# Eight accumulating operations on VectorE pick the features, with the choice in PSUM

**Profiler page.** The page is one execution under the profiler, slowest core; times in us unless marked ns, Lnnn a source line. Parts: engine busy times, 40 slices in busy tenths (PEclk is TensorE's granted clock), DMA queues, the critical chain, the costliest instruction groups (busy, mean ns, idle before and its releaser), DMA issues. The chain is left out here.

```text
span 7926.6 us, 217947 instructions
## 1 busy us (share of the span) xinstructions
PE 7123.9 (90%) x74510; PEld 5211.8 (66%) x74510; DVE 6564.5 (83%) x7897; ACT 4860.3 (61%) x11212; POOL 5927.2 (75%) x3528
## 2 busy tenths in 40 slices
PE   8799999999999999999999999899999997888864
PEld 4577777777777777777777777644444443555542
DVE  7799999999999999999999999822322324999976
ACT  7778878878878877878878877611111112555530
POOL 1499999999999999999999999800000002999964
PEclk9999999999999999999999999999999998999975
DMA  5500000000000000000000000022222112333325
GB/s 209 165 0 17 17 0 17 17 0 17 17 0 17 17 0 17 17 0 17 17 0 17 17 0 6 37 83 74 90 82 88 74 64 102 103 102 102 103 90 159
DMA packets 198189, 389.94 MB, mean 49 GB/s; under 512 B 26225, under 2 KB 51889, under 8 KB 186545
## 3 DMA queue, kind: packets, MB, share of 16 engines
q1 hardware_dynamic: 189088, 370.45, 14.0%
q10 hardware_dynamic: 8976, 17.83, 0.6%
HBM read 208.52 MB, written 179.70 MB: 49 GB/s over the span
## 5 line engine op out<-in xcount | busy, mean ns | idle before, releaser
L494 POOL TENSOR_TENSOR scan_hc<-scan_h,scan_cb 128x1024 f32<-128x1024 f32 x2048 | 4776.3, 2367 | 103.4 <-PE scan_y L617 82.2
L659 DVE TENSOR_TENSOR_SCAN scan_h<-scan_a,scan_carry,scan_u 128x512 f32<-128x512 f32 x4096 | 4800.1, 1252 | 16.4 <-PE scan_u L606 8.4
L553 ACT ACTIVATE scan_a<-scan_dt,scan_aneg 128x512 f32<-128x512 f32 x4096 | 2658.2, 708 | 7.4 <-ACT scan_yo L533 7.4
L606 PE MATMUL scan_u<-scan_dg,scan_v 64*128 64x128 f32 x32768 | 2380.9, 285 | 312.7 <-DVE scan_h L659 268.8
L606 PEld LDWEIGHTS scan_u<-scan_dg,scan_v 64*128 64x128 f32 x32768 | 1992.2, 188 | 793.2 <-DVE scan_h L659 555.9
L617 PE MATMUL scan_y<-scan_ident,scan_hc 128*128 128x128 f32 x16408 | 2251.8, 280 | 14.2 <-ACT scan_yo L533 9.8
L617 PEld LDWEIGHTS scan_y<-scan_ident,scan_hc 128*128 128x128 f32 x16408 | 1758.0, 140 | 271.0 <-ACT scan_yo L533 15.7
L524 ACT ACTIVATE scan_dg<-scan_half,scan_bt 128x64 f32<-128x64 f32 x4096 | 1139.2, 341 | 6.0 <-DVE scan_onward L645 5.3
L164 POOL TENSOR_TENSOR mid_r<-mid_ve,mid_half_neg 128x4 f32<-128x4 f32 x32 | 32.4, 1012 | 1267.5 <-DVE mid_ve L132 780.2
L545 ACT ACTIVATE scan_carry<-scan_h,scan_onward 128x4 f32 (+1 forms) x1008 | 302.9, 301 | 934.6 <-DVE scan_h L659 934.4
L871 ACT ACTIVATE mid_rt<-mid_pb 128x512 f32<-128x512 f32 x64 | 38.2, 597 | 610.1 <-PE mid_pb L945 610.1
(11 more groups left out here) (215 smaller groups left out, 6818.0 us busy)
## 6 DMA issues: line engine op xcount, KB each, us to landing
scratch_y<-scan_yo ACTq DMA_DIRECT2D x17, 1024.0 KB, 4.3
pre_x<-in_x SPq DMA_DIRECT2D x16, 1024.0 KB, 5.7
scratch_dt<-pre_dt SPq DMA_DIRECT2D x16, 1024.0 KB, 5.8
scratch_vr<-pre_vr SPq DMA_DIRECT2D x16, 1024.0 KB, 4.7
scan_dt<-scratch_dt SPq DMA_DIRECT2D x16, 1024.0 KB, 5.3
scan_v<-scratch_vr SPq DMA_DIRECT2D x32, 512.0 KB, 7.7
mid_yr<-scratch_y SPq DMA_DIRECT2D x16, 1024.0 KB, 6.9
mid_x<-in_x SPq DMA_DIRECT2D x16, 1024.0 KB, 8.1
```

The source lines that it names most:

```text
L494: pool.tensor_tensor(hc[:, q].rearrange("p n (r j) -> p n r j", j=P), h[:, q].rearrange("p n (r j) -> p n r j", j=P), cb[:, bass.ds(b * NS ...
L553: ins = act.activation(a[:, q, n, :], dt[:, par, q, :], ACT.Exp, scale=aneg[:, q, bass.ds(m * 2 + n, 1)])
L606: mm = pe.matmul(u_ps[:, q % 2, g, k * HP:(k + 1) * HP, :], v[row, par, k, q, :], dg[row, buf, k], start=True, stop=True)
L659: ins = dve.tensor_tensor_scan(h[:, q, n, :], a[:, q, n, :], u_ps[:, q % 2, :, :, n].rearrange("p g t -> p (g t)"), carry[:, q, bass.ds(m ...
```

**Starting point.**

| what | us |
|---|---|
| time, median of 3 runs (lowest to highest) | 7930.12 (7928.04 to 7930.15) |
| the profiled execution's own time | 7928.37 |
| its span | 7926.6 |
| TensorE busy in the span | 7123.9 (90%) |
| VectorE busy | 6564.5 (83%) |
| GpSimd busy | 5927.2 (75%) |
| ScalarE busy | 4860.3 (61%) |

**Computes.**

```python
xn = (x - mu) * rsqrt(var + 1e-5) * ln_gamma + ln_beta
xf = xn.reshape(N, D)                                  # N = 8192, D = 512
input_sigs = sign(xf)
best_cluster = argmax(input_sigs @ cluster_sigs.T)     # 8 clusters of 8 tiles
in_cluster = cluster_assign[None, :] == best_cluster[:, None]
tile_idx = argmax(where(in_cluster, input_sigs @ tile_sigs.T, -inf))
x_slice = take_along_axis(xf, DIMS[tile_idx], axis=1)  # the 8 features of the tile
```

**Patch.** GpSimd's `pick` and VectorE's `limits` are dropped. `route` writes the one-hot row and the cluster sums to a part of the PSUM tile `ak_ps` that holds the copy of `k` in the rest of the item. It then runs eight operations on VectorE, one for each of the 8 features of a tile: each multiplies the 64 features with that place by the one-hot row, and accumulates the sum into one column of `xs`. ScalarE copies the one-hot row from PSUM to `oh` (`kept_choice`), and copies `k` to PSUM only after that (`own_keys`).

```diff
-ts = sb("ts", [P, NT]); cl = sb("cl", [P, NT // 8]); key = sb("key", [P, NT]); kmax = sb("kmax", [P, 1]);
+ts = sb("ts", [P, NT]); cl = ak_ps[:, 1, 0, 0:NT // 8]; chosen = ak_ps[:, 1, 1, 0:NT]; key = sb("key", [P, NT]); kmax = sb("kmax", [P, 1]);
...
-            def pick(i, par, m):
-
-                after.wait(pool, i, S_OH)
-                hold(pool, ticks_pool)
-                pool_b.inc(pool.tensor_tensor(pr[:].rearrange("p (e n) -> p n e", e=8), xf[:].rearrange("p (n e) -> p n e", e=8),
-                                              oh[:, bass.ds(par * (L // P) + m, 1), :].rearrange("p o (n e) -> p (o n) e", e=1).broadcast_to([P, NT, 8]), ALU.mult))
-            pipelined(pool, ITEMS, [(3, more_keys), (1, root), (3, last_keys), (1, features), (3, ends_keys), (1, flip), (3, ends_reads), (3, totals), (4, keys), (1, pick)])
+            pipelined(pool, ITEMS, [(3, more_keys), (1, root), (3, last_keys), (1, features), (3, ends_keys), (1, flip), (3, ends_reads), (3, totals), (4, keys)])
...
+                chosen_kept.wait_all(dve, i - 1)
...
-                after.inc(dve.tensor_scalar(at(oh), key[:], kmax[:, 0:1], None, ALU.is_equal))
-
-            def limits(i, par, m):
+                after.link(dve, dve.tensor_scalar(chosen, key[:], kmax[:, 0:1], None, ALU.is_equal))
+                hold(dve, ticks_dve)
                 routed.begin(i)
-                at = lambda t: t[:, bass.ds(par * (L // P) + m, 1), :].rearrange("p o n -> p (o n)")
-
-                pool_b.wait_all(dve, i)
-                hold(dve, ticks_dve)
-                routed.inc(dve.tensor_reduce(at(xs), pr[:].rearrange("p (e n) -> p e n", e=8), AX.X, ALU.add))
-            pipelined(dve, ITEMS, [(1, state), (1, norms), (0, limits), (1, centred), (4, decays), (1, route), (3, spread_scores)])
+                row = at(xs)
+                for e in range(8):
+                    last = dve.scalar_tensor_tensor(out=pr[:, :, e], in0=xf[:, e:D:8], scalar=1.0, in1=chosen, op0=ALU.mult, op1=ALU.mult, accum_out=row[:, e:e + 1])
+                routed.inc(last)
+
+            pipelined(dve, ITEMS, [(1, state), (1, norms), (1, centred), (4, decays), (1, route), (3, spread_scores)])
...
-                for n, src in enumerate((a, k)):
-                    diagonal.inc(act.copy(ak_ps[:, n], src[:, par]))
+                diagonal.inc(act.copy(ak_ps[:, 0], a[:, par]))
                 diagonal.inc(act.copy(rr[:].rearrange("p j w c -> p (j w) c")[:, 0:SUB * W:W + 1], r[:, par]))
+
+            def own_keys(i, par, m):
+                if not isinstance(i, int) or i >= 4:
+                    chosen_kept.wait_all(act, i - 4)
+                diagonal.inc(act.copy(ak_ps[:, 1], k[:, par]))
+
+            def kept_choice(i, par, m):
+                chosen_kept.begin(i)
+                routed.wait_all(act, i)
+                hold(act, ticks_act)
+                chosen_kept.inc(act.copy(oh[:, bass.ds(par * (L // P) + m, 1), :].rearrange("p o n -> p (o n)"), chosen))
...
                 pool_b.wait_all(act, i - 1)
+                routed.wait_all(act, i - 1)
...
-            pipelined(act, ITEMS, [(4, own_reads), (3, pad_keys), (1, normed), (2, attended), (3, scores), (1, signs), (1, kept), (2, outputs), (2, scale_state)])
+            pipelined(act, ITEMS, [(4, own_reads), (0, kept_choice), (4, own_keys), (3, pad_keys), (1, normed), (2, attended), (3, scores), (1, signs), (1, kept), (2, outputs), (2, scale_state)])
```

More of the change, by code:

```diff
@@ L1044, in core_phase @@
         ot = sb("ot", [P, Q, P]); s = sb("s", [P, 2, Q, P]); kept_s = sb("kept_s", [P, Q, P])
-        x3 = sb("x3", [P, D]); xo = sb("xo", [P, 2, D]); xf = sb("xf", [P, D]); sg = sb("sg", [P, D // 8, 9]); signs_of = sg[:, :, 0:8]; pr = sb("pr", [P, D])
+        x3 = sb("x3", [P, D]); xo = sb("xo", [P, 2, D]); xf = sb("xf", [P, D]); sg = sb("sg", [P, D // 8, 9]); signs_of = sg[:, :, 0:8]; pr = sb("pr", [P, D // 8, 8])
         wo = sb("wo", [P, Q, D]); gam = sb("gam", [P, D]); bet = sb("bet", [P, D])
@@ L1055, in core_phase @@
         slopes = sb("slopes", [P, Q, GRID]); slope_sign = sb("slope_sign", [P, Q])
-        consts = sem("consts"); ticks_dve = sem("ticks_dve"); ticks_pool = sem("ticks_pool"); ticks_sp = sem("ticks_sp"); ticks_pe = sem("ticks_pe")
+        consts = sem("consts"); ticks_dve = sem("ticks_dve"); ticks_pool = sem("ticks_pool"); ticks_sp = sem("ticks_sp"); ticks_pe = sem("ticks_pe"); ticks_act = sem("ticks_act")
         pool_ready = sem("pool_ready"); slope_sum = sem("slope_sum"); slope_signs = sem("slope_signs"); tiles_ready = sem("tiles_ready"); zeroed = sem("zeroed"); opened = sem("opened"); key_read = sem("key_read"); sgn_made = sem("sgn_made"); sgn_ready = sem("sgn_ready")
@@ L1090, in core_phase @@
         S_STATE, S_X3, S_VE, S_RT, S_SHIFT, S_OH = 1, 2, 6, 11, 12, 16
-        pool_b = Count(sem("pool_b"), 5)
+        pool_b = Count(sem("pool_b"), 4)
         B_XF, B_FLIP = 3, 4
         routed = Count(sem("routed"), 1)
+        chosen_kept = Count(sem("chosen_kept"), 1)
         act_r = Count(sem("act_r"), 6)
@@ L1159, in _ @@
             pipelined(sp, ITEMS, [(5, load_decays), (3, load_rows), (1, store)])
+            chosen_kept.wait_all(sp, ITEMS - 1)
             routed.wait_all(sp, ITEMS - 1)
@@ L1367, in route @@
                 dve.wait_ge(key_read, i + 2)
+                chosen_kept.wait_all(dve, i - 1)
                 by_cluster = lambda t: t[:].rearrange("p (c n) -> p c n", n=8)
-                after.link(dve, dve.tensor_reduce(cl[:], by_cluster(ts), AX.X, ALU.add))
-                after.link(dve, dve.scalar_tensor_tensor(out=by_cluster(key), in0=cl[:].rearrange("p (c n) -> p c n", n=1).broadcast_to([P, NT // 8, 8]), scalar=256.0, in1=by_cluster(ts), op0=ALU.mult, op1=ALU.add))
+                after.link(dve, dve.tensor_reduce(cl, by_cluster(ts), AX.X, ALU.add))
+                after.link(dve, dve.scalar_tensor_tensor(out=by_cluster(key), in0=cl.rearrange("p (c n) -> p c n", n=1).broadcast_to([P, NT // 8, 8]), scalar=256.0, in1=by_cluster(ts), op0=ALU.mult, op1=ALU.add))
                 after.link(dve, dve.tensor_reduce(kmax[:], key[:], AX.X, ALU.max))
-                after.inc(dve.tensor_scalar(at(oh), key[:], kmax[:, 0:1], None, ALU.is_equal))
-            def limits(i, par, m):
+                after.link(dve, dve.tensor_scalar(chosen, key[:], kmax[:, 0:1], None, ALU.is_equal))
+                hold(dve, ticks_dve)
                 routed.begin(i)
-                at = lambda t: t[:, bass.ds(par * (L // P) + m, 1), :].rearrange("p o n -> p (o n)")
-                pool_b.wait_all(dve, i)
-                hold(dve, ticks_dve)
-                routed.inc(dve.tensor_reduce(at(xs), pr[:].rearrange("p (e n) -> p e n", e=8), AX.X, ALU.add))
-            pipelined(dve, ITEMS, [(1, state), (1, norms), (0, limits), (1, centred), (4, decays), (1, route), (3, spread_scores)])
+                row = at(xs)
[3 more added lines that the diff above has]
+            pipelined(dve, ITEMS, [(1, state), (1, norms), (1, centred), (4, decays), (1, route), (3, spread_scores)])
         @block.scalar
@@ L1387, in _ @@
             act_r.start(act)
+            chosen_kept.start(act)
             scaled.start(act)
```

**Forecast.** VectorE was taken as the bound in the stage changed. Per item 2.3 + 0.1 - 0.5 - 0.05 = 1.85 us, times 64 items 118 us more: 8048 us, range 7970 to 8125; slower 0.91.

**Effect.** New time over old: 1.0088, so slower.

The changed kernel takes 7997.59 us, median of 4 runs (7993.87 to 7998.07), against 7929.73 us for the kernel before in the same runs: 67.9 us more, a ratio of 1.0088 (95% interval 1.0075 to 1.0101). Over 64 items that is 1.06 us per item. The profiled execution took 7998.07 us, its span 7996.3 us.

The account below looks back on a forecast made before the run.

Parts of the forecast that it names:

- GpSimd's multiplication ends no wait of VectorE's: In each item, dropping GpSimd's multiplication by the choice was to save VectorE no waiting, as VectorE's program sets the period.
- The sum hides behind the root: VectorE's 0.69 us sum over the products runs while GpSimd takes the root; dropping it returns only about 0.05 us.
- Eight steps at 0.29 us, 2.3 us per item: Eight added VectorE operations over 64 elements, ahead of the mask: 0.15 to 0.37 us each, 0.29 likely, 2.3 us per item.
- The key's operation: VectorE's 0.75 us operation over 64 elements, beside GpSimd's multiplication: cluster sums in PSUM were to save 0.5 us per item.
- Waiting for the choice: On VectorE, the choice must now also be waited for before the added operations: 0.1 us more per item.

**Why the prediction held, and which term of it was too large.**

The main cause: VectorE's program sets the period of an item, and the change puts eight accumulating operations into it, 1.51 us per item with nothing to hide behind. Of what it takes away, GpSimd's multiplication and VectorE's sum were not on the path; only about 0.5 us of the operation that makes the key was. The changed kernel took 7997.59 us against 7929.73 us, 67.9 us more. The forecast was 8048 us, 118 us more, with a range from 7970 to 8125 us. The direction and the mechanism held; the size of the increase was forecast 1.7 times too large.

- *GpSimd's multiplication ends no wait of VectorE's.* This held. With the multiplication and the sum over its products both dropped from the kernel before and nothing put in their place, the time was 7924.13 us against 7926.65 us (ratio 0.9997, 0.9988 to 1.0007). GpSimd was busy for as much of the ten items as VectorE, 144.46 and 144.44 of 152.90 us, and still its 1.08 us were worth nothing.
- *The sum hides behind the root.* This held. The sum took 0.69 us on VectorE while GpSimd took the root; with it gone, VectorE waits 0.71 us in the same place. The forecast had 0.05 us coming back; nothing came, the stretch being 0.87 us before and 0.88 us after.
- *Eight steps at 0.29 us, 2.3 us per item.* This is the term that was mis-sized. A step costs 0.19 us, eight of them 1.51 us; leaving out four of the eight gave back 48.75 us, 0.19 us for each in every item (the two kernels were timed in different sets of runs, between which the kernel before differed by 3 us). The forecast stood 0.06 us above the 0.226 us of an operation over 64 elements, for the writing out of the sum; the step costs less than even that length. The trace shows a step and the read of its sum as two instructions, but the read starts in the same instant as the next step (both at 7010.65), and consecutive steps overlap: 267 ns long, 0.19 us apart. The Trainium skill says so of the number of instructions, in "VectorE: DVE Perf Modes", section "Two Vector instructions with no wait between them": an operation that writes out its accumulator is two instructions. The trace agrees, with 512 of each in 64 items.
- *The key's operation, which adds the weighted cluster sums to the 64 tile scores, gets 0.5 us shorter with those sums in PSUM.* This held: 729 ns became 224 ns. With the cluster sums alone put back to SBUF it was 718 ns again and the kernel took 8026.48 us, 28.9 us more; in an item of that kernel where GpSimd stood idle it was 0.23 us. The Trainium skill has the mechanism in "SBUF — State Buffer", section "Who interferes with whom": a VectorE instruction with two SBUF inputs contends with a GpSimd instruction that reads SBUF. The trace agrees: in the item read, the operation ended within 0.1 us of the GpSimd multiplication beside it.
- *Waiting for the choice (the one-hot row) costs 0.1 us.* Too small: the next instruction starts 0.54 us after the choice does, where it was 0.27 us, so 0.27 us.
- Not forecast at all: the choice now starts 0.25 us after the largest key's start instead of 0.39 us, 0.14 us less. Before, it was written to a place that a register gives, and now to a fixed one. The trace of the kernel before fits this reason: it has a register operation for the choice in 60 of the 64 items, and in the other four, the first and the last three, where the place is fixed, the choice already started 0.25 to 0.26 us after. The cost has in part moved: now the steps write to places from registers, and in those four items of the changed kernel the first step starts 0.43 to 0.44 us after the choice instead of 0.54 us. No run changed this alone.

Together 1.51 + 0.27 - 0.52 - 0.14 + 0.01 = 1.13 us for the item that was read, close to the 1.14 us by which items in the middle of the phase grew. Over 64 items it would be 72 us, against 67.9 us measured; the last three items grew by only 1.6 us together. Nearly all of the miss is in the steps, forecast 0.8 us too dear; the rest together was 0.07 us too cheap.

That the choice lies in PSUM is what keeps the loss so small. With the choice in SBUF and all else as changed, the kernel took 8093.14 us, 95.6 us more, and the mean of a step went from 267 to 482 ns.

**What to carry to other kernels.**

An engine that is as busy as the bound is not therefore on the path: look at what the bounding engine waits for, and whether an instruction that goes was only filling a wait, for then the wait stays. Price a run of short instructions by the spacing of their starts, not by the sum of their lengths. On VectorE beside a busy GpSimd, put one of two inputs in PSUM: here that was worth 0.45 us per item for one operation (28.9 us / 64) and 1.49 us for eight (95.6 us / 64).

**What the runs showed of the hardware.**

The read of an accumulated sum cost no time that can be seen: 82 ns long, it starts together with the next operation, and four operations with their reads came to 0.19 us apiece in the measured time. What the eight would take without accumulating was not tried. Each group of eight also writes to places that a register gives, and the trace shows no gap between the eight for it; the first of them starts about 0.11 us later in the loop, with registers, than in the items with fixed places (0.54 against 0.43 us after the choice). Where VectorE's operations with two SBUF inputs met GpSimd, it was VectorE that took longer in the items read: GpSimd's multiplication took 0.86 us beside them, and 0.86 us in the changed kernel (858 and 855 ns on average over 64 items). Where GpSimd was idle, the same operations with two SBUF inputs took 0.23 us (the key) and 0.27 us (a step), as with one input in PSUM.
